# Turning token blocks by DMA instead of by TensorE in a layer norm, attention and ternary FFN kernel

**Profile.** One profiled execution on the slowest core, in us unless ns is written; L12 is line 12 of the kernel. 1 busy time (PEld: TensorE's weight loads), 2 busy tenths in 40 slices (PEclk: granted clock), 3 DMA queues, 4 the chain that ended last, 5 costly groups with the idle time before them and its releaser, 6 DMA issues.

```text
span 1646.9 us, 28715 instructions
## 1 busy us (share of the span) xinstructions
PE 1586.5 (96%) x10753; PEld 730.4 (44%) x10753; DVE 1164.9 (71%) x2499; ACT 937.5 (57%) x1941; POOL 1056.2 (64%) x551
## 2 busy tenths in 40 slices
PE   6899998989999999999999999999999999998998
PEld 3455554534444443444444444444444444443433
DVE  6674535559877877877687777767776777675657
ACT  4354332326575776668576756665675657565640
POOL 2233334105994999499679949895989599985200
PEclk9899999989999999999999999999999999999999
DMA  5554453451014101310311033114213322212224
GB/s 202 177 168 172 133 173 105 125 161 32 32 30 103 36 30 39 78 42 24 97 49 37 14 104 93 62 49 132 73 51 94 87 81 68 77 40 65 84 84 180
DMA packets 118307, 143.44 MB, mean 87 GB/s; under 512 B 8580, under 2 KB 84376, under 8 KB 118168
## 3 DMA queue, kind: packets, MB, share of 16 engines
q1 hardware_dynamic: 118168, 141.60, 27.8%
HBM read 83.63 MB, written 57.67 MB: 86 GB/s over the span
## 4 chain that ended last, share of the span: by engine, by line
PE 59%; POOL 14%; DVE 3%; issue 2%; ACT 0%; DMA 0%; SPq 0%; POOLq 0%; DVEq 0%; ACTq 0%
PE o_ps L1201 13%; POOL acc L1395 12%; PE mx_ps L108 11%; PE st_ps L1165 11%; PE ff_ps L1266 7%; PE ff_ps L1250 6%; PE mx_ps L1219 4%; PE mx_ps L1235 4%; PE st_ps L1168 2%; PE mx_ps L1215 1%; DVE mx L118 1%; DVE den L1469 1%; POOL o L1406 1%; POOL s_tl L1401 0%; DVE acc L1500 0%
## 5 line engine op out<-in xcount | busy, mean ns | idle before, releaser
L1327 ACT ACTIVATE w<-st_ps 128x512 f32<-128x512 f32 (+1 forms) x1152 | 596.1, 572 | 384.4 <-PE st_ps L1165 213.4
L1395 POOL TENSOR_TENSOR acc<-acc,w 128x2048 f32<-128x2048 f32 x142 | 643.4, 4531 | 5.7
L118 DVE TENSOR_REDUCE mx<-mx_ps 128x1 f32<-128x512 f32 x752 | 502.4, 685 | 132.3 <-PE mx_ps L108 124.2
L108 PE MATMUL mx_ps<-kb,qc 96*128 96x512 f16 (+2 forms) x1232 | 423.0, 353 | 6.2 <-PEq L261 5.2
L1165 PE MATMUL st_ps<-qc,kb 98*128 98x512 f16 (+3 forms) x1280 | 355.6, 351 | 8.2 <-ACT w L1327 8.0
L1201 PE MATMUL o_ps<-w,vq 128*32 128x512 f32 (+3 forms) x2560 | 294.9, 542 | 0.0
L116 DVE CUSTOM_DVE_ANT_0 mx_ps<-mx_ps,mask_qk 128x128 f32<-128x128 f32 x480 | 235.5, 494 | 56.4 <-PE mx_ps L108 53.6
L1401 POOL TENSOR_TENSOR s_tl<-q,s_hd 128x256 f16<-128x256 f32 x160 | 112.0, 703 | 223.0 <-ACT s_hd L1356 222.9
L108 PEld LDWEIGHTS mx_ps<-kb,qc 96*128 96x128 f16 x1232 | 117.7, 97 | 216.4 <-DVE mx L118 68.3
L1165 PEld LDWEIGHTS st_ps<-qc,kb 98*128 98x128 f16 x1280 | 118.6, 99 | 163.0 <-ACT w L1327 90.8
L1250 PE MATMUL ff_ps<-xf,fc_T 128*128 128x256 f16 x1280 | 188.9, 272 | 0.0
(11 more groups left out here) (159 smaller groups left out, 1836.8 us busy)
## 6 DMA issues: line engine op xcount, KB each, us to landing
xin<-in_L_attn_X SPq DMA_DIRECT2D x8, 1024.0 KB, 7.3
qk_split<-qk_head SPq DMA_DIRECT2D x64, 128.0 KB
qk_split<-qk_tail SPq DMA_DIRECT2D x64, 128.0 KB
v_split<-v SPq DMA_DIRECT2D x32, 256.0 KB, 3.9
qc<-qk_split SPq DMA_DIRECT2D x32, 256.0 KB, 3.9
vq<-v_split SPq DMA_DIRECT2D x16, 512.0 KB, 5.3
xf<-xf_split SPq DMA_DIRECT2D x16, 512.0 KB, 3.9
gate<-g SPq DMA_DIRECT2D x32, 256.0 KB, 2.2
```

What stands on the lines that cost most here:

```text
L108: return nc.tensor.matmul(bank[:, 0:w], q[0:96, h, i * P:(i + 1) * P], k[0:96, h, 0:w], start=True, stop=True)
L118: return nc.vector.tensor_reduce(mx[:, k % 2, c, JT * h + i:JT * h + i + 1], bank[:, 0:w], AX.X, ALU.max)
L1327: nc.scalar.activation(w32[:, n % W_RING, h, 0:cols], st_ps[:, (HQ * n + h) % 3, 0:cols], ACT.Exp, scale=SCALE).then_inc(s_exp, 1)
L1395: nc.gpsimd.tensor_tensor(acc[:], first[:], w32[:, n % W_RING], ALU.add).then_inc(s_add, 1)
```

**Starting point.**

| What | Value |
|---|---|
| Median of three runs | 1646.53 us |
| Profiled execution, its own time | 1648.65 us |
| Span of its trace | 1646.9 us |
| Mean granted TensorE clock | 0.983 of full speed |
| TensorE matmul (PE) busy | 1586.5 us, 96% |
| VectorE (DVE) busy | 1164.9 us, 71% |
| GpSimd (POOL) busy | 1056.2 us, 64% |
| ScalarE (ACT) busy | 937.5 us, 57% |
| DMA, mean rate | 143.44 MB, 87 GB/s |

**Reference program.**

```python
def reference(X, ln_g, ln_b, Wq, bq, Wk, bk, Wv, bv, Wo, bo, w_fc, w_proj):
    xn = _layernorm(X)                       # (x - m) / sqrt(v + 1e-5)
    # attention branch: it normalises xn once more
    mu, var = mean(xn), mean(square(xn - mu))
    Xn = (xn - mu) * rsqrt(var + 1e-5) * ln_g + ln_b
    Q, K, V = (split_heads(Xn @ W + b) for W, b in ((Wq, bq), (Wk, bk), (Wv, bv)))
    A = softmax(where(causal, Q @ K^T / sqrt(32), -inf))
    s = merge_heads(A @ V) @ Wo + bo
    # feed-forward branch: ternary weights, 512 -> 1280 -> 512
    h = square(relu(xn @ ternarize(w_fc)^T))
    g = silu(h @ ternarize(w_proj)^T)
    return X + s * g
```

**Modification.** Each token group is turned once, unscaled. The second normalisation's scale, one number per token, is applied after the matmul: for V as ScalarE's scale per partition, for Q and K by VectorE as a row that is stored to DRAM and loaded back spread over the partitions. Only groups 0 and 1 are still turned on TensorE (four units each). For groups 2 to 7 ScalarE writes an f16 head of the tokens, GpSimd the f16 tail, and two DMA transposes (128 x 2048 f16 each) write the turned tokens; they are issued by SyncE in the middle of the group ahead. Statistics and normalisation move two groups ahead. A Q or K item is now taken out of PSUM by VectorE, ScalarE makes the f32 value and the f16 head, and GpSimd the f16 tail. The turned tokens are stored in a different order of axes, which the feed-forward matmuls of the attention block read in pieces of 128.

```diff
-AFTER = 2
 RING = 4
 GROUPS = B * CH
 
 
 def group_units(g):
 
-    if g == 0:
-        return [("x", 0, "a", j) for j in range(JT)] + [("x", 0, "f", j) for j in range(JT)]
-    return [("x", g, part, j) for j in range(JT) for part in ("f", "a")]
+    return [("x", g, j) for j in range(JT)]
+
+
+def turned(g):
+
+    return 32 * (g // 2)
+
+
+def turned_after(g):
+
+    return 5 if g == 1 else 3
...
-            turns.append(group_units(0)[i])
         if i >= 8:
-            turns += group_units(1)[2 * (i - 8):2 * (i - 7)]
-    elif g + 1 < GROUPS and 0 <= i - AFTER < 2 * JT:
-        turns.append(group_units(g + 1)[i - AFTER])
+            turns.append(group_units(1)[i - 8])
     if (g, i) == (1, 5):
         turns.append(("g", O))
     if (g, i) in ((1, 8), (3, 3)):
...
-        xn2 = sb("xn2", [P, JT, D], F32)
         st6, mv = sb("st6", [P, JT, 6], F32), sb("mv", [P, JT, 2], F32)
-        var1, r1, var1_r, var2, var2_eps, r2 = (sb(n, [P, JT], F32) for n in ("var1", "r1", "var1_r", "var2", "var2_eps", "r2"))
-        f_head, f_tail = sb("f_head", [P, 2, KT, G], F16), sb("f_tail", [P, 2, KT, G], F16)
-        a_head, a_tail = sb("a_head", [P, 2, KT, G], F16), sb("a_tail", [P, 2, KT, G], F16)
-        qk32 = sb("qk32", [P, RING, G], F32)
+        var1, r1, var1_r, var2, var2_eps = (sb(n, [P, JT], F32) for n in ("var1", "r1", "var1_r", "var2", "var2_eps"))
+        r2, r2_v, r2_row = sb("r2", [P, 2, JT], F32), sb("r2_v", [P, 2, JT], F32), sb("r2_row", [P, 2, G], F32)
+        f_head, f_tail = sb("f_head", [P, 2, JT, KT, P], F16), sb("f_tail", [P, 2, JT, KT, P], F16)
+        x16 = sb("x16", [P, 2, JT, D], F16)
+        qk_wide, qk32 = sb("qk_wide", [P, RING, G], F32), sb("qk32", [P, RING, G], F32)
         qk_head, qk_tail = sb("qk_head", [P, RING, G], F16), sb("qk_tail", [P, RING, G], F16)
         v32 = sb("v32", [P, JT, D], F32)
...
+                def store_second_scale(g):
+                    sp.wait_ge(s_r2, g + 1)
+                    sp.dma_start(r2_dram[g].rearrange("(j p) -> p j", p=P), r2[:, g % 2], allow_slow_non_contiguous=True).then_inc(st_r2, 16)
+
+                def load_second_scale(g):
+                    sp.wait_ge(st_r2, 16 * (g + 1))
+                    if g >= 2:
+                        sp.wait_ge(s_pa, QK_PER * (g - 1))
+                    sp.dma_start(r2_row[:, g % 2], r2_dram[g].rearrange("(a n) -> a n", a=1).to_broadcast([P, G])).then_inc(ld_r2, 16)
+
+                def turn_tokens(g):
+
+                    u = g % 2
+                    sp.wait_ge(s_xt, JT * (g - 1))
+                    sp.wait_ge(s_pj, PJ_PER * (g - 1))
+                    sp.wait_ge(st_xf[u], 64 * (g // 2))
+                    for part, to in enumerate((f_head, f_tail)):
+                        sp.dma_start(to[:, u].rearrange("p j k n -> p (j k) n"), x16[:, part].rearrange("p j d -> p (j d)"),
+                                     transpose=True).then_inc(ld_f[u], 16)
+
                 def store_xf(g):
                     it, u = divmod(g, 2)
-                    sp.wait_ge(s_tt, max(UNIT[t] for t in group_units(g)) + 1)
+                    if g >= 2:
+                        sp.wait_ge(ld_f[u], turned(g))
+                    else:
...
                         for part, src in enumerate((f_head, f_tail)):
-                            sp.dma_start(xf_dram[it * 2 + 8 * u + h, :, part], src[:, u, :, 256 * h:256 * (h + 1)]).then_inc(st_xf[u], 16)
+                            sp.dma_start(xf_dram[it * 2 + 8 * u + h, :, part], src[:, u, 2 * h:2 * h + 2]).then_inc(st_xf[u], 16)
...
+                store_second_scale(0)
                 load_x(1)
+                load_second_scale(0)
...
+                        if i == 3 and 0 < g < GROUPS - 1:
+                            store_second_scale(g + 1)
+                        if i == 6 and 0 < g < GROUPS - 1:
+                            load_second_scale(g + 1)
+                        if i == turned_after(g) + 1 and 0 < g < GROUPS - 1:
+                            turn_tokens(g + 1)
...
                     if g == 0:
+                        store_second_scale(1)
                         store_xf(0)
                     for j in range(JT):
-                        sp.wait_ge(s_pa, PJ_PER * g + QK_PER + j + 1)
+                        if g == 0 and j == 2:
+                            load_second_scale(1)
+                        sp.wait_ge(s_va, JT * g + j + 1)
...
+                    if g >= 2:
+                        pool.wait_ge(st_r2, 16 * (g - 1))
+                        pool.wait_ge(s_va, JT * (g - 1))
+                    nc.gpsimd.tensor_tensor(r2[:, g % 2], var2_eps[:], kept["half"][:], ALU.pow).then_inc(s_r2, 1)
                     pool.wait_ge(s_r2, g + 1)
-                    for j in range(JT):
-                        pool.wait_ge(s_xn, JT * g + j + 1)
-                        if g:
-                            pool.wait_ge(s_tp, AT["x", g - 1, "a", j] + 1)
-                        nc.gpsimd.tensor_scalar(xn2[:, j], xn[:, j], r2[:, j:j + 1], 1.0, ALU.mult, ALU.mult).then_inc(s_xn2, 1)
+                    nc.gpsimd.tensor_scalar(r2_v[:, g % 2], r2[:, g % 2], V_SHIFT, 1.0, ALU.mult, ALU.mult).then_inc(s_r2v, 1)
 
...
-                    if g > 0 and g + 1 < GROUPS:
-                        spread(g + 1)
-                        spread_again(g + 1)
...
                             else:
-                                pool.wait_ge(s_ph, QK_PER * g + i)
+                                pool.wait_ge(s_pt, QK_PER * g + i)
+                            pool.wait_ge(s_xt, JT * (g - 1) + max(0, min(JT, i - turned_after(g) + JT - 1)))
...
-                        pool.wait_ge(s_pa, PJ_PER * g + i + 1)
+                        pool.wait_ge(s_ph, n + 1)
                         if n >= RING:
                             pool.wait_ge(st_qk[i % RING], 32 * (n // RING))
-                        nc.gpsimd.tensor_scalar(qk_head[:, i % RING], qk32[:, i % RING], 1.0, 0.0, ALU.mult, ALU.add).then_inc(s_ph, 1)
-                    if g == 0:
-                        spread_again(1)
+                        nc.gpsimd.tensor_tensor(qk_tail[:, i % RING], qk32[:, i % RING], qk_head[:, i % RING], ALU.subtract).then_inc(s_pt, 1)
+                        j = i - turned_after(g) + JT - 1
+                        if 0 < g < GROUPS - 1 and 0 <= j < JT:
+                            pool.wait_ge(s_xh, JT * (g - 1) + j + 1)
+                            nc.gpsimd.tensor_tensor(x16[:, 1, j], xn[:, j], x16[:, 0, j], ALU.subtract).then_inc(s_xt, 1)
+                    if g + 2 < GROUPS:
+                        spread(g + 2)
+                        spread_again(g + 2)
...
                 def head(unit):
-                    _, g, part, j = unit
+                    _, g, j = unit
                     act.wait_ge(s_tp, AT[unit] + 1)
-                    if part == "f" and g >= 2:
-                        act.wait_ge(st_xf[g % 2], 64 * (g // 2))
-                    dst = f_head if part == "f" else a_head
-                    nc.scalar.activation(dst[:, g % 2, :, P * j:P * (j + 1)],
+                    nc.scalar.activation(f_head[:, g, j],
...
-                        act.wait_ge(s_pj, PJ_PER * g + i + 1)
                         if i < QK_PER:
-                            n = QK_PER * g + i
+                            n, (m, mt) = QK_PER * g + i, divmod(i, KT)
+                            act.wait_ge(s_pa, n + 1)
                             if n >= RING:
                                 act.wait_ge(s_pt, n + 1 - RING)
-                            m, mt = divmod(i, KT)
+                                act.wait_ge(st_qk[i % RING], 32 * (n // RING))
                             if g == 0 and mt == 0:
                                 act.wait_ge(s_tr, OTHER["b", m, 1 if m == Q else 0] + 1)
-                            nc.scalar.activation(qk32[:, i % RING], pjs[:, i % RING], ACT.Identity, scale=kept["unscale"][:, m:m + 1],
-                                                 bias=qk_bias[:, m, mt:mt + 1]).then_inc(s_pa, 1)
+                            nc.scalar.activation(qk32[:, i % RING], qk_wide[:, i % RING], ACT.Identity,
+                                                 bias=qk_bias[:, m, mt:mt + 1])
+                            nc.scalar.activation(qk_head[:, i % RING], qk_wide[:, i % RING], ACT.Identity,
+                                                 bias=qk_bias[:, m, mt:mt + 1]).then_inc(s_ph, 1)
                         else:
+                            act.wait_ge(s_pj, PJ_PER * g + i + 1)
+                            act.wait_ge(s_r2v, g + 1)
                             if g:
                                 act.wait_ge(st_v[i - QK_PER], 16 * g)
-                            elif i == QK_PER:
-                                act.wait_ge(s_tp, AT["b", V, 0] + 1)
-                            nc.scalar.activation(v32[:, i - QK_PER], pjs[:, i % RING], ACT.Copy, scale=V_SHIFT).then_inc(s_pa, 1)
```

(130 more changed lines are left out.)

2 lines of the change are left out of this document (removed).

**Estimate beforehand.** The prediction took TensorE as the bound in the front block (busy 279.55 of 290 us). It summed 1646.5 - 24.6 (transposes) - 4 (waits) + 3 (new stalls) = 1621 us, range 1610 to 1638.

**Effect.** Change in run time: +2.5%.

The changed kernel takes 1687.24 us (median of four runs, 1684.25 to 1688.28) against 1646.20 us of before: 41.0 us more, a ratio of 1.0248 with a 95% interval of 1.0235 to 1.0261. The profiled execution took 1686.28 us, its span is 1684.4 us.

What follows compares the result with a forecast made beforehand.

Steps and rivals of the forecast that it cites:

- Removing 56 transpose units from TensorE gives 24.6 us, and about 4 us of waits go with them: 56 of 64 units leave TensorE at 0.44 us each, 24.6 us; of its 10.5 us idle, 4 us go too.
- VectorE, ScalarE and GpSimd stay under TensorE's bound: In the front block the other engines stay under TensorE; ScalarE, with 50 us more for second passes, far below 265 us.
- Rings of four at each step keep the longer way out of PSUM from reaching TensorE: In the front block, four-slot rings should keep the longer PSUM exit's latency from TensorE; no cost was entered.
- The transposes are there in time, since eight items or 21 us follow them: Each group's 2 x 512 KB, turned from mid-group, arrive within the remaining eight items, about 21 us, even at half plain rate.
- Three us of new stalls at group boundaries: An allowance of 3 us for new stalls between token groups, added back to the forecast time.
- The way to the other side that was named, transposes that "block the stores behind them", with 1666 us: Quarter-rate or store-blocking DMA transposes: TensorE waits about 8 us before six groups, about 1666 us; chance of slower 0.09.

**Why the prediction was wrong.**

The forecast was 1621 us, in a range of 1610 to 1638, and the kernel took 1687.24 us. The main cause is a DMA that the forecast had no term for: the store of the second normalisation's scales, eight times 512 separate 4-byte elements, in SyncE's one queue just ahead of the transposes. With the same 2 KB written as 128 runs of 16 bytes, at the same place, the kernel took 1636.38 us, 50.9 us less, and was faster than the kernel before (ratio 0.9940, 0.9923 to 0.9957).

In the traces the loss reads as follows, against the kernel with the scales stored once and plain copies for the transposes (1613.57 us, 73.7 us less than the changed kernel). In the front block from 60 us on TensorE is idle for 61.2 us instead of 5.6, and busy for 264.81 us instead of 250.39 with the same work, at a granted clock of 0.90 on average instead of 0.99: 55.6 us of waits and 14.4 us of slower clock.

- **Removing 56 transpose units from TensorE gives 24.6 us, and about 4 us of waits go with them: right.** An item still takes 2.59 us. With the scales stored only once and the transposes replaced by plain copies the kernel took 1613.57 us, 30.4 us less than before, against 28.6 us in the sum. The two terms were not measured apart by a run; in the traces of the front block TensorE's busy time fell by 29.2 us (at a granted clock of 0.99 against 0.97) and its idle time by 4.8.
- **VectorE, ScalarE and GpSimd stay under TensorE's bound: right over the whole stretch, not item by item.** From 60 to 386 us they are busy for 123.78, 128.60 and 127.00 of 326 us. GpSimd's subtraction took 1205 ns; the guess, half as much again as 725, was 1088. But in the first half of a group GpSimd also makes the tails of the next tokens, and in group 5 it fills a buffer as well: 4.3 us per item, against TensorE's 2.59.
- **Rings of four at each step keep the longer way out of PSUM from reaching TensorE: right by itself, wrong as a conclusion.** In the kernel of 1613.57 us this way is whole, and TensorE is busy for 250.39 of 256 us. But a ring's slot comes free when its store has landed, and the store has to be issued first. With SyncE held up, ScalarE waited 114.0 us for stores, and the V items that come after in its order were late: in group 5 it took them out of PSUM from 304.26 us on, and TensorE had finished them by 292.8. TensorE's weight loads stood 30.2 us, five times, for them, largely in the same pauses as its matmuls for the turned tails. The tails came last there (about 307.2 us), so in that group this way alone would have held TensorE until about 305, nearly as long. Another 8.9 us, in two waits, TensorE stood behind ScalarE for the turned weights of the feed-forward branch.
- **The transposes are there in time, since eight items or 21 us follow them: this step failed, and not by the transposes' speed.** The second of a pair landed 4.4 us after its issue (median of six). The 21 us were counted from when TensorE had finished the fourth item, but SyncE got to the transposes much later. In group 5 it was 26.3 us later: 12.2 us until GpSimd, at the end of the way out of PSUM, had the last tail tile ready, and 14.0 us until SyncE had gone through the group's earlier stores, the scattered store and what that held up. With the scales in runs of 16 bytes these were 11.5 and 6.0 us. From the scale store's issue to the end of the first transpose's issue it took 16.37 us on average, and 9.26 us with runs of 16 bytes. Five times TensorE stood for turned tails, 39.1 us together, and ran on at 1.2 GHz after such a wait (four matmuls in 1.86 us instead of 1.03).
- **Three us of new stalls at group boundaries: mis-sized.** The true price has two parts. The scattered stores cost 49.4 us: that much came back when seven of the eight were left out (1637.89 us). The transposes cost 24.3 us over plain copies of the same tiles, 1637.89 against 1613.57 us. The likely reason is that issuing a pair holds SyncE for 8.5 to 9.3 us in groups 2 to 6 even with no scattered store ahead of it, against 1.8 us for the copies; from the first issue to the landing of the second the pair takes about 11 us and the copies about 9, an estimate from the issue times and the median landings. No run separated the issue times from the transposes' traffic. The two prices add up to the 73.7 us because they are differences of the same three times.
- **The way to the other side that was named, transposes that "block the stores behind them", with 1666 us:** the direction was right and the culprit was mostly another. It priced eight us of waiting before each of six groups, 48 us; the waits for turned tails were 39.1 us, and the waits for the scale row and behind ScalarE and the slower clock came on top, so that 1666 us was too little. With seven of the eight scattered stores left out and the transposes kept, the change was a small gain (ratio 0.9952, 0.9932 to 0.9971).

One of the waits is the scale row itself. In group 1 TensorE stood 10.2 us because VectorE could not take the first item out of PSUM: the row of scales could be loaded only at 85.53 us. Its store was issued at 68.16 us; SyncE needed until then for the stores behind it, one of which took 3.85 us to issue, and for a last wait of 4.0 us for the scale store to land. With runs of 16 bytes that wait is 0.4 us.

The Trainium skill, in "DMA: Bandwidth & Descriptors", section "Specifications", puts 512 bytes as the smallest transfer for line rate and says that below it the DMA engine does a read-modify-write. By that rule, runs of 4 and of 16 bytes fall alike; the measurement sets them far apart, 32.3 us over the kernel for the same 128 pieces. The Trainium skill, in the same page's section "Rules for kernel authors", warns that a strided last dimension becomes one descriptor per element and advises to make it contiguous. The trace agrees: the contiguous form has 3072 small packets fewer (eight times 512 - 128), and it gave back 50.9 us. The number of pieces alone is not the price, though, as 128 pieces of 4 bytes show. The Trainium skill's "Advanced Engine Details and Errata", section "DMA Advanced Topics", has transposes as fast as regular DMAs; here the pair landed soon enough, but replacing it by plain copies made the kernel 24.3 us faster, probably because its issue holds the queue.

**What to carry to other kernels.**

When one engine issues all DMAs, its queue is a resource like TensorE: add up the issue times of a group, ask for each new DMA what it holds up behind it, and look for the small ones first, because bytes say nothing of it. A helper row of a few hundred numbers should be laid out so that each partition writes one contiguous run, and the order be put right elsewhere. A lead counted in items of the compute engine holds only if the issuing engine is not itself behind, and a wait that it causes is paid again in part in the granted clock after it (14.4 us of clock to 55.6 us of waits here). The lead should also be counted from when the last engine in the chain has its tile ready: here that was 12 us behind TensorE before SyncE had any part in it.

**What the hardware showed that I had not expected.**

- A store of 512 elements of 4 bytes landed after 14.1 us (median), one of 128 such elements after 12.8 us, and one of 128 runs of 16 bytes after 7.0 us. The price does not show at its own issue (1.21 us) but at the second or third DMA behind it (7.72 us for a store that otherwise takes 0.5 to 1.3 us, or 10.80 us for a transpose that otherwise takes 6.08).
- The price by number of 4-byte elements is far from proportional: 128, 256 and 512 of them in seven stores put the kernel at 1668.65, 1674.52 and 1687.24 us, and no such store at 1637.89 us.
- A DMA transpose of 128 x 2048 f16 took SyncE about 6 us (the first of a pair) and 2 to 3 us (the second) to issue in groups 2 to 6, where a plain copy of the same tile took 1.18 and 0.60 us.
